# Attention on one core: the first half's shift issued ahead of the projection, and the mask products released half by half

## The edit

In each body TensorE now issues the shift of the first half before the projection, where both halves were issued after it. In the masked attention, the mask product of banks 0 and 1 now waits only for the exponentials of the first half of the tile before, and that of banks 2 and 3 for the second half. Number types, sizes and the number of instructions on data stay as they are.

```diff
             def _(pe):
                 def scores(t, u):
                     b = t // BT
-                    if not below(t, 1):
-                        pe.wait_ge(expd, 2 * t)
                     if masked:
                         for r in range(GROUPS):
+                            if t and r % 2 == 0:
+                                pe.wait_ge(expd, 2 * t - 1 + r // 2)
                             pe.matmul(psS[:, r, 0:GW].rearrange("p (j k) -> p j k", k=KEYW)[:, :, 0:KEYS], ident_b[:],
                                       mask8[:, t % BT:t % BT + 1, :].to_broadcast([P, HG, KEYS]),
                                       start=True, stop=False, skip_group_check=True)
+                    elif t:
+                        pe.wait_ge(expd, 2 * t)
...
                     if ok(t):
                         turn_probs(t, u, 0)
                         turn_probs(t, u, 1)
+                    if ok(t + 1):
+                        shift(t + 1, 1 - u, 0)
                     if ok(t - 3):
                         project(t - 3)
                     if from_end(t, TILES, 1):
                         tail.tensor(pe, t - TILES)
                     if ok(t + 1):
-                        shift(t + 1, 1 - u, 0)
                         shift(t + 1, 1 - u, 1)
                     if ok(t):
                         turn_probs(t, u, 2)
```

## The computation

```python
scores = jnp.einsum('bhqd,bhkd->bhqk', Q, K) * scale
scores = jnp.where(attn_mask, jnp.float32(-1000000000.0), scores)   # layer 0 only
probs = jax.nn.softmax(scores, axis=-1)
ctx = jnp.einsum('bhqk,bhkd->bhqd', probs, V)
...
return ctx @ W_o + b_o
```

## Where the time went without the edit

| what | value |
|---|---|
| median time of the kernel | 1340.04 us |
| profiled execution, its own time | 1343.99 us |
| profiled execution, span | 1342.3 us |
| TensorE (PE) busy over the span | 1163.0 us, 87% |
| VectorE (DVE) busy over the span | 764.1 us, 57% |
| PE busy, 140 to 160 us (masked attention) | 20.00 of 20.00 us |
| PE busy, 900 to 920 us (attention without mask) | 20.00 of 20.00 us |
| granted TensorE clock in both stretches | 1.00 |
| PE idle ahead of the shift (L904), whole kernel | 5.3 us |
| PE idle ahead of the mask product (L889), whole kernel | 2.6 us |
| PE idle ahead of the score product (L895), whole kernel | 3.4 us |
| PE idle ahead of the context transpose (L938), whole kernel | 1.8 us |

### One profiled run, no edit

One profiled execution on the slowest core, in us unless ns is written; L12 is line 12 of the kernel. 1 busy time (PEld: TensorE's weight loads), 2 busy tenths in 40 slices (PEclk: granted clock), 3 DMA queues, 4 the chain that ended last, 5 costly groups with the idle time before them and its releaser, 6 DMA issues. The chain is left out here.

```text
span 1342.3 us, 26011 instructions
## 1 busy us (share of the span) xinstructions
PE 1163.0 (87%) x8528; PEld 811.7 (60%) x8528; DVE 764.1 (57%) x2032; ACT 513.4 (38%) x1049; POOL 406.1 (30%) x495
## 2 busy tenths in 40 slices
PE   7799999685565389999999358999989999999998
PEld 4378887453342278888877224788855455555554
DVE  4277778674445146666656495788872434334331
ACT  6555555231221034544533146666641222222221
POOL 5260000467475435556555253600000000000000
PEclk9899999797677789999999769899999999999999
DMA  8199100262136555446544390000000000000000
GB/s 179 30 311 392 46 2 2 79 112 102 52 109 211 180 159 161 153 150 182 161 131 126 129 372 20 2 2 2 2 1 1 16 17 17 0 16 16 16 16 17
DMA packets 100754, 123.94 MB, mean 92 GB/s; under 512 B 33984, under 2 KB 76051, under 8 KB 100631
## 3 DMA queue, kind: packets, MB, share of 16 engines
q1 hardware_dynamic: 86807, 87.98, 22.2%
q0 software_dynamic: 13824, 34.38, 7.2%
HBM read 61.78 MB, written 64.72 MB: 94 GB/s over the span
## 5 line engine op out<-in xcount | busy, mean ns | idle before, releaser
L1847 PE MATMUL psA<-H,B 128*128 128x512 f16 x1024 | 223.5, 379 | 0.0
L1774 DVE SCALAR_TENSOR_TENSOR H<-psA,H 128x512 f16<-128x512 f32 x128 | 88.3, 690 | 208.2 <-ACT H L1815 208.2
L1533 POOL DMA_INDIRECT y_rows<-YB,pair x160 | 155.5, 972 | 139.1 <-issue 79.9
L1815 ACT ACTIVATE H<-psA 128x512 f16<-128x512 f32 x128 | 76.4, 597 | 252.7 <-PE psA L1847 252.7
L1847 PEld LDWEIGHTS psA<-H,B 128*128 128x128 f16 x1024 | 100.1, 98 | 119.3
L1643 PE MATMUL psH<-W,XT 128*128 x640 | 167.5, 385 | 0.3 <-issue 0.3
L203 POOL TENSOR_SCALAR var<-mv 128x4 f32<-128x4 f32 x32 | 13.4, 418 | 509.0 <-DVE mv L197 507.9
L1206 POOL DMA_INDIRECT x_rows<-XN,slot_s x128 | 127.3, 995 | 75.3 <-issue 44.6
L806 DVE TENSOR_TENSOR PLT<-psT,PHT 128x512 f16<-128x512 f32 (+1 forms) x192 | 114.3, 597 | 38.7 <-ACT PHT L857 38.1
L857 ACT ACTIVATE PHT<-psT 128x512 f16<-128x512 f32 (+1 forms) x192 | 94.4, 525 | 103.1 <-PE psT L916 103.1
L1643 PEld LDWEIGHTS psH<-W,XT 128*128 128x128 f32 x640 | 110.4, 193 | 10.2 <-issue 1.0
(11 more groups left out here) (249 smaller groups left out, 2053.5 us busy)
## 6 DMA issues: line engine op xcount, KB each, us to landing
XG<-x_rows SPq DMA_DIRECT2D x160, 134.0 KB
y_rows<-zero_row SPq DMA_DIRECT2D x4, 4096.0 KB, 27.1
G<-y_rows SPq DMA_DIRECT2D x7, 2048.0 KB, 10.2
x_rows<-zero_row SPq DMA_DIRECT2D x33, 134.0 KB, 7.5
X<-in_x SPq DMA_DIRECT2D x8, 512.0 KB, 7.0
QT<-in_w SPq DMA_DIRECT2D x1, 4096.0 KB, 16.1
out_x<-OUT SPq DMA_DIRECT2D x8, 512.0 KB
y_rows<-YB,pair POOLq DMA_INDIRECT x160
```

The source lines that it names most:

```text
L1533: pool.indirect_dma_start(y_rows[:, :], bass.IndirectOffsetOnAxis(ap=pair[u // HALF][:, u % HALF:u % HALF + 1], axis=0), YB[u][:], None, b ...
L1774: dve.scalar_tensor_tensor(out=H[layer][1][:, o], in0=psA[k % 4][:], scalar=0.0, in1=H[layer][0][:, o], op0=ALU.max, op1=ALU.subtract).the ...
L1847: last = pe.matmul(psA[k % 4][:], W[:, c, o * P:(o + 1) * P], src[part][:, c], start=n == 0, stop=n == 2 * n_in - 1)
```

## A guess before measuring

The prediction took TensorE to bound the steady tiles of both attentions, busy 20.00 of 20.00 us. Its terms summed as 1340.0 + 13.4 (waits) + 2.6 (edge tiles) - 3 (idle time) = 1353 us, range 1343 to 1361 us.

## Timing with the edit

Change in run time: +0.91%.

The changed kernel takes 1357.15 us (median of 14 runs, 1349.82 to 1366.54) against 1344.33 us for the kernel before (median of 14 runs on the same chips, 1338.42 to 1351.85). The ratio is 1.0091 with a 95% interval of 1.0062 to 1.0119, so the change makes the kernel about 12 us slower. The profiled execution after has a span of 1349.5 us against 1342.3 us; stages that the change does not touch differ by a few microseconds from run to run, so the two attentions are read by themselves.

What follows compares the result with a forecast made beforehand.

Steps and rivals of the forecast that it cites:

- The length of the chain: Projection, residual add and context transpose through psM: 1.64 us from the projection's start to the transpose, starting 0.37 us later.
- The size per tile: Wait before the context transpose in both attentions: 0.26 us per masked tile, 0.17 us without mask, over 31 tiles each.
- the 0.11 us of room before the change: Masked tile before the change: the 1.64 us chain fits the 1.75 us gap from projection to context transpose, without visible wait.
- The prediction's sum: Whole kernel: 1340.0 + 13.4 + 2.6 - 3 = 1353 us, slower; slower by over 0.3% got chance 0.78.
- The two correcting terms: Credit of 3 us for idle time before shift, mask and score products; charge of 2 to 3 us for edge tiles.
- The strongest counter-case: Steady tiles: residual add released early enough, only idle time goes, 1336 us; faster by over 0.3% got 0.09.

## Review

### Why the prediction was right, and where it was not

**The outcome and its main cause.** Slower was forecast, by 13 us to 1353 us within 1343 to 1361 us, and slower it is: 1357.15 us, by a ratio of 1.0091 (1.0062 to 1.0119), about 12 us, to the kernel before, whose median over the longer series is 1344.33 us. The main cause is the one forecast: TensorE waits before the context transpose, in every steady tile of both attentions, for the residual add that follows the projection. Two runs show it. With the whole change kept and only the context transpose moved behind the value products, the kernel took 1348.91 us, ratio 0.9999, and the tiles went from 5.36 to 5.08 us and from 4.81 to 4.54 us. With the residual add made 0.19 us longer and nothing else touched, the changed kernel's tiles grew by exactly 0.19 us each.

**The length of the chain was right.** The chain is projection, residual add on VectorE, context transpose, all on the bank `psM`. The prediction took 1.64 us from the start of the projection to the context transpose, from a tile at the end of the attention, where nothing else holds the chain. The changed kernel shows 1.63 us in a masked tile (138.13 to 139.76) and 1.64 us in one without mask (934.85 to 936.49). The forecast that the chain starts later by the issue time of half the shift, 0.37 us, holds too: the projection starts 137.76 to 138.13, 0.37 us, behind the first shift. The first shift starts 0.95 us behind the first probability transposes (136.81 to 137.76), where the projection used to start 0.93 us behind them (140.86 to 141.79), so the chain starts 0.39 us later in the tile.

**The size per tile was right within 0.03 us.** 0.26 us per masked tile was forecast and 5.36 - 5.08 = 0.28 us measured; 0.17 us per tile without mask, and 4.81 - 4.62 = 0.20 us measured (0.196 from the unrounded means). The 0.17 us were a guess between 0.11 and 0.26 us for two kinds of tile that the prediction had not counted. The trace has them in turn: tiles of 4.54 us with a gap of 1.75 us, which grew by 0.27 us, and tiles of 4.67 us with a gap of 1.90 us, which grew by 0.14 us. The prediction counted 31 tiles in each attention; over the first 26 tile lengths of each, the growth is 6.8 + 5.2 = 12.0 us, where 13.4 us were forecast.

**The step that was wrong: the 0.11 us of room before the change.** The prediction said that before the change the chain of 1.64 us fitted into the gap of 1.75 us from the start of the projection to that of the context transpose, "so the wait just does not show". The wait was there already. In the kernel before, the residual add started at 142.98 us, just when VectorE came free of the low part of the first chunk of probabilities (what their rounding to float16 leaves over; 142.38 plus 0.68 us, less the usual small overlap of such rows), and the context transpose came 0.56 us behind it, as in the changed kernel and at the end of the attention (0.57 us). The gap was 1.75 us because VectorE's queue held the add back by 0.12 us (it started 1.19 us behind the projection and 1.07 us behind it after the change), not because TensorE was late. The subtraction of 0.11 us came out all the same, since it is the same 0.11 us whoever holds the add back. In every other tile without mask VectorE was 0.15 us later still, which is the gap of 1.90 us. Two runs bear it out: in the kernel before, a residual add made 0.19 us longer lengthened the masked tile by its full 0.19 us, and moving the context transpose behind the value products shortened it from 5.08 to 5.01 us. What the change did was to hand the residual add's start over from VectorE's own queue to the projection, and to push it later.

**A small part was not foreseen: the split itself,** that is, the shift's two halves issued apart, with the projection between them. Once the wait is out of the way, the early shift costs the masked tile 0.07 us (5.08 against 5.01 us with the context transpose late in both) and gains 0.03 us without mask (4.54 against 4.57 us). The two pairs of the shift take 0.37 us (137.76 to 138.13) and 0.45 us (138.81 to 139.26) of issue, the four matmuls in one run took 0.74 us (142.47 to 143.21): 0.08 us more. Without mask the split costs the same 0.07 us (4.54 against 4.47 us in the shorter tiles), but in every other tile a wait of 0.20 us for VectorE's low part goes away. So the masked tile's 0.28 us are 0.21 us of longer wait (0.28 us after less 0.07 us before) and 0.07 us of split. The prediction's sum came out close because the chain, not the issue, sets the tile, and so the split hides inside the wait.

**The two correcting terms were both too large.** The prediction credited 3 us for idle time that goes away; the masked attention reaches its first context transpose 18.77 - 16.97 = 1.8 us earlier, the other attention only 17.91 - 17.67 = 0.24 us. It charged 2 to 3 us for tiles with late maxima; the last two full tiles grew from 12.59 to 12.83 us together with mask and from 12.23 to 12.62 us without, and with the three short tiles behind them the ends cost 0.9 us. That their errors partly cancel is luck: the forecast of 13 us is 13.4 + 2.6 - 3, and the traces have 12.0 + 0.9 - 2.0 = 10.9 us. The timing says 12 us.

**The strongest counter-case did not come.** It was that the residual add is released early enough for the transpose not to wait. The rows show the opposite: the context transpose starts 0.50 us behind the last two probability transposes, which need 0.22 us when nothing is waited for, and its weight load stands still for 0.33 us 27 times in the masked attention and 26 times in the other.

**The half-by-half mask wait is neutral by itself.** With only this part of the change kept, the kernel gave a ratio of 0.9992 (0.9963 to 1.0020) and left the tiles at 5.08 and 4.61 us and the first context transpose at 19.00 us, so it does not bring the 1.8 us at the start by itself; the attention without mask, whose wait is unchanged, slowed down all the same.

**What the wait guards, and what the busy time hides.** The wait on the residual add guards a bank and not the values: the transpose writes the left half of `psM`, the add reads the right half. The Trainium skill, "PSUM — Partial Sum Buffer", section "PSUM bank collisions raise a hardware error", says that two engines must not use one bank on the same partitions at once even at disjoint columns. No run here shows a collision, and taking the wait away was not tried. The Trainium skill, "Perfetto Trace Analysis", section "Tensor Engine Instruction (MATMUL, LD_WEIGHTS)", says that the end time of a matmul in the trace is worked out and not observed. The traces agree with caution of that kind. Before the change TensorE reads 20.00 of 20.00 us busy between 140 and 160 us, though 0.07 us of each masked tile are a wait that a run removed; after it 19.64 us, which is 0.1 us of idling per tile where 0.28 us are a wait.

### What to carry to other kernels

Before moving an instruction on an engine that looks fully busy, list what the instructions behind it release: moving the shift forward was free for ScalarE, but it pushed the projection 0.39 us back in the tile, and the projection led through another engine back to TensorE within the same tile. A gap larger than the chain inside it is not slack until it is known which engine held the chain back; lengthening the middle instruction by a known amount (0.19 us here, all of which showed in the masked tile) tells. And where two transfers of a bank between engines follow each other in one body, put the engine's largest independent block between them: 0.9 us of value products between residual add and transpose took the wait out, with and without the change.

### What the runs showed of the hardware that was not expected

- A wait can be missing from the busy account and from the named waits. In the kernel before, TensorE reads 20.00 of 20.00 us busy with a wait of 0.07 us in each masked tile. After the change the wait is 0.28 us, of which the matmul rows leave 0.12 us open, and the trace puts the stop of the weight load down to "issue" (8.9 us, 27 times). In steady tiles the row named the residual add only when it was made 0.19 us longer ("[0.31 <-DVE X L823]").
- Splitting four float32 matmuls of 128x312 into two pairs with four of 128x256 between them costs 0.08 us of issue (0.37 + 0.45 us against 0.74 us in one run).
- Four VectorE adds of 64 columns from PSUM took 0.61 us together, one of 256 columns 0.42 us: three more instructions for the same data cost 0.19 us, about 0.06 us each.
